# A fused attention and expert kernel: the row maxima of a group are taken together, normalizations go in halves, and the second tile table comes in nine pieces

## The chip, the cores and the metric

The kernel runs on one core of a Trainium2 chip. The metric is the device time of one execution in microseconds (us), the median of several. The core has a matrix engine (PE, with its weight load PEld), VectorE (DVE), ScalarE (ACT), GpSimd (POOL) and SyncE (SP); each runs its own instructions strictly in their order and waits for the others by semaphores.

## The reference

```python
x = x + attn(_layernorm(x))              # x (2, 2048, 128), one head of 64
    qkv = einsum("bnd,ed->bne", x, w_qkv); sim = einsum("bid,bjd->bij", q, k) * scale
    attn = softmax(where(causal, sim, -max)); out = einsum("bij,bjd->bid", attn, v)
    return einsum("bnd,od->bno", out, w_out) + b_out
x = x + ffn(_layernorm(x))               # 8 experts, F = 512
    logits = xf @ gate_w; top_w, top_idx = top_k(logits, 2); top_w = softmax(top_w)
    combine = zeros((t, e)).at[arange(t)[:, None], top_idx].add(top_w)
    h = gelu(einsum("td,edf->tef", xf, w1) + b1)        # exact gelu
    y = einsum("tef,efd->ted", h, w2) + b2; out = einsum("ted,te->td", y, combine)
```

The kernel computes only the two chosen experts of a token. It sorts tokens by expert into tiles of 128 rows.

## The kernel before

**Attention** goes over 8 groups G0 to G7 of 512 query rows, which are 4 tiles of 128 rows; G0 to G3 are the first sequence and G4 to G7 the second. The front of a group is a string of stages. LN1: VectorE takes `bn_stats` of 4 tiles (L602), aggregates them (L608) and adds epsilon (`veps`, L613), and POOL takes the root (`rstd`, L464). NORM1: VectorE writes the normalized tiles `xn` (L671). XT: PE transposes them (L965) and ACT copies them out as `xT` (L513). QP, KP, VP: PE makes Q, K and V (L971, L975); ACT rounds Q and K to the high halves `q_hi` and `k_hl`, and VectorE writes what is left, the low halves `q_lo` (L682) and `k_hl` (L686). MX: PE computes scores of 128 queries by 512 keys (L986 and L989), and VectorE takes the maximum of each row (`mpart`, L695), once for each pair of tile and key group, so 4, 8, 12 or 16 times. MR: VectorE takes the maximum over the parts (`mneg`, L704), PE turns that into a row (L994), and ACT writes it into the last row of `q_lo` (L533). AS: for each block of 128 keys PE computes the scores again, now with the maximum taken off (L1009, L1010, L1013), ACT exponentiates (L540), and PE multiplies by V three steps later (L914).

**The back** of a group: OE and OP (output projection, residual, L712 and L717), LN2 and NORM2 (the same two stages as LN1 and NORM1; normalized `rows` at L734, root on POOL at L468), X2T (PE transposes, L1030), LG (logits, L1036, and the two largest on VectorE), RT (weights; `egap` is an exponential, on ACT but for the last group, where POOL takes it at L481), RK (each token's place among its expert's, L1047 to L1050, L782 to L791), SC (POOL scatters the rows to memory, two DMAs for each tile, L475).

**The tile tables** say which expert each of the 71 expert tiles belongs to. T1 and TM build the first, for 32 tiles, after G4; T2 and TM the second, for the others, after G7: small VectorE instructions (L820 to L850, `places` L641 to L644, `slots` L648 to L652, the last of which writes `vals`), one PE sum (TM, L1056), and L809 to L816. SP and VectorE read the tables by register loads; each load of eight entries is a TENSOR_LOAD on VectorE too.

**The expert tiles** B0 to B70 begin when the last attention steps end, so the back of G6 and of G7 and the second table stand among them. For a tile PE makes the first product (L940), the transpose of a later tile's rows (L927) and the second product (L953); VectorE copies out the transposed rows (`xgT`, L620), prepares the weight block (`w_st`, L626), and adds the bias and scales (`y_ring`, L633 and L636); ACT does the gelu (L576); POOL sends the result away (L484).

**What sets the order.** The list `timed` gives each stage a place on a time axis whose unit is one attention step or one expert tile. PE follows the list; ACT, VectorE and POOL follow it with a shift for each stage (`ACT_LATE`, `DVE_LATE`, `POOL_LATE`). Nothing is moved at run time. PSUM banks go round in three.

Of the kernel before, what the change touches and what calls it, by code (L numbers as in the profile page):

```python
# [5 lines left out]
def preln_attention_moe(nc, x, w_qkv, w_out, b_out, gate_w, w1, b1, w2, b2, out):  # L6
# [154 lines left out]
    with ctx:  # L161
# [252 lines left out]
        def _(pool):  # L414
# [172 lines left out]
        def _(dve):  # L587
# [12 lines left out]
            def layernorm_stats(G, stats_of, mv_of, veps_of, ready):  # L600
                for t in range(GT):
                    ins = v.bn_stats(stats_of[:, t], xs_[:, G * GT + t])  # L602
                    if t < GT - 1:
# [2 lines left out]
                link(ins)
                for t in range(GT):
                    ins = v.bn_aggr(mv_of[:, t], stats_of[:, t])  # L608
                    if t < GT - 1:
                        ins.then_inc(vec, 1)  # L610
                        links[0] += 1
                link(ins)
                v.tensor_scalar(veps_of[:, :], mv_of[:, :, 1], EPS, None, ALU.add).then_inc(ready, 1)  # L613
# [25 lines left out]
            def places():  # L639

                link(v.tensor_reduce(lowest[:, :], below[:, :], AX.X, ALU.add))  # L641
                link(v.tensor_tensor(cum8[:, :, :], incl[:, :, :], act_e[:, :].unsqueeze(1).to_broadcast((P, E, E)), ALU.mult))
# [12 lines left out]
            for stage, G, n in DVE_ORDER:
# [4 lines left out]
                if stage == "LN1":  # L660
                    dve.wait_ge(x_in[G], 16)
                    wait_count(dve, xn_ready, G)
                    wait_count(dve, rstd_ready, G)
                    layernorm_stats(G, stats, mv, veps, var_ready)
                elif stage == "NORM1":
# [4 lines left out]
                    for t in range(GT):  # L670
                        ins = v.tensor_scalar(xn[:, r, t], xs_[:, G * GT + t], mv[:, t, 0:1], rstd[:, t:t + 1],  # L671
                                              ALU.subtract, ALU.mult)
                        if t < GT - 1:
                            ins.then_inc(vec, 1)
                            links[0] += 1
                    ins.then_inc(xn_ready, 1)
# [419 lines left out]
```

## Time and profile before

| | |
|---|---|
| time, median of 3 runs | 373.45 us (373.28 to 373.62) |
| profiled execution | 371.31 us, its span 369.5 us |
| busy, share of the span | PE 86%, DVE 66%, ACT 44%, POOL 44% |
| granted TensorE clock, mean | 0.953 |

The span runs from the first to the last instruction that the profiler records, and the execution has 1.81 us around it. Attention fills the span to about 206 us, then come the expert tiles. A granted clock of 1.00 is TensorE's upper level, 2.4 GHz, and 0.50 the lower, 1.2 GHz.

### The profile page before, as it was taken

What the parts mean: (1) busy time and instruction counts of PE and PEld (TensorE: products, weight loads), DVE (VectorE), ACT (ScalarE), POOL (GpSimd) and SP (SyncE); (2) the same over time, 40 slices, a digit from 0 to 9 for tenths busy, and PEclk for the clock granted to TensorE, in tenths of its full rate; (3) what the DMA queues carried; (4) which work ended last, traced back from release to release, by engine and by line L of the source; (5) the groups of instructions that cost most, each with busy time, mean ns of one, the idle gap of its engine ahead of it and who ended that gap; (6) DMA issues with size and microseconds to landing.
All of it is one profiled execution on the core that took longest, in us unless ns stands there. A gap on an engine that the chain in (4) does not pass through costs nothing.

```text
span 369.5 us, 7964 instructions
## 1 busy us (share of the span) xinstructions
PE 317.2 (86%) x2152; PEld 246.9 (67%) x2152; DVE 242.7 (66%) x925; ACT 164.2 (44%) x450; POOL 161.7 (44%) x192
## 2 busy tenths in 40 slices
PE   1787889979979888997999899859999999999920
PEld 1455546545644544754665799759999999999920
DVE  5774847975745584877445687658666666666566
ACT  2344344234453444431433666425566665555610
POOL 6201010737406210534527377776555555555571
PEclk9999999989999999997699999969999999999975
DMA  3990000100001000000034022233213222249038
GB/s 103 296 343 29 0 0 3 38 23 29 30 0 38 22 2 1 32 29 29 23 75 107 24 61 79 73 96 101 75 52 97 72 74 75 66 134 292 27 94 246
DMA packets 39035, 27.62 MB, mean 75 GB/s; under 512 B 4703, under 2 KB 35778, under 8 KB 38994
## 3 DMA queue, kind: packets, MB, share of 16 engines
q1 hardware_dynamic: 30450, 16.56, 17.0%
q0 software_dynamic: 4320, 8.47, 6.8%
q10 hardware_dynamic: 4224, 2.10, 1.9%
q8 instruction: 19, 0.31, 0.3%
q14 instruction: 22, 0.18, 0.2%
HBM read 15.95 MB, written 11.61 MB: 75 GB/s over the span
## 4 chain that ended last, share of the span: by engine, by line
PE 69%; DVE 11%; issue 7%; POOL 4%; ACT 3%; DMA 2%; DVEq 1%; SPq 0%; ACTq 0%; POOLq 0%
PE st L940 16%; PE pv L953 15%; PE pv L914 12%; PE wk L971 4%; PE st L1009 4%; PE wk L986 4%; PE st L1010 4%; PE wk L1025 2%; PE wk L1036 2%; POOL expert_results L484 2%; DMA spare<-expert_results 1%; PE wk L965 1%; POOL dispatched_rows L475 1%; DVE xn L671 1%; PE wk L994 1%
## 5 line engine op out<-in xcount | busy, mean ns | idle before, releaser
L576 ACT ACTIVATE hT<-st,b1T 128x128 f32<-128x128 f32 x284 | 81.1, 367 | 63.2 <-PE st L940 63.0
L475 POOL DMA_INDIRECT dispatched_rows<-rows,slot x64 | 63.2, 987 | 82.0 <-DVE slot L791 65.7
L484 POOL DMA_INDIRECT expert_results<-y_ring,xg x71 | 70.7, 995 | 54.7 <-DVE y_ring L636 47.7
L940 PE MATMUL st<-xgT,w_st 128*128 128x128 f32 x568 | 77.0, 279 | 3.8 <-DVE w_st L626 2.1
L953 PE MATMUL pv<-w_sb,hT 128*128 x568 | 75.7, 277 | 0.0
L540 ACT ACTIVATE prob<-st 128x512 f32<-128x512 f32 (+1 forms) x80 | 42.6, 532 | 74.2 <-PE st L1010 46.0
L914 PE MATMUL pv<-prob,V 128*65 128x512 f32 (+3 forms) x160 | 74.6, 549 | 0.0
L940 PEld LDWEIGHTS st<-xgT,w_st 128*128 128x128 f32 x568 | 70.4, 195 | 4.6 <-DVE w_st L626 2.7
L953 PEld LDWEIGHTS pv<-w_sb,hT 128*128 128x128 f32 x568 | 69.8, 194 | 0.0
L695 DVE TENSOR_REDUCE mpart<-wk 128x1 f32<-128x512 f32 (+2 forms) x80 | 45.8, 605 | 13.3 <-PE wk L989 7.4
L986 PE MATMUL wk<-k_hl,q_hi 128*128 128x512 f32 (+2 forms) x80 | 39.3, 529 | 3.9 <-DVE mpart L695 2.2
L1009 PE MATMUL st<-q_hi,k_hl 128*128 128x512 f32 (+1 forms) x80 | 39.1, 489 | 0.0
L633 DVE TENSOR_TENSOR y_ring<-pv,b_all 128x128 f32<-128x128 f32 x71 | 20.6, 290 | 22.4 <-PE pv L953 21.8
L626 DVE COPY w_st<-w_sb 128x512 f32 x71 | 30.8, 436 | 1.1 <-issue 1.1
L1010 PE MATMUL st<-q_lo,k_h 65*128 65x512 f32 (+1 forms) x80 | 30.7, 384 | 0.0
L914 PEld LDWEIGHTS pv<-prob,V 128*65 128x65 f32 x160 | 21.1, 147 | 7.9 <-issue 1.4
L986 PEld LDWEIGHTS wk<-k_hl,q_hi 128*128 128x128 f32 x80 | 15.0, 190 | 16.2 <-issue 13.4
L464 POOL TENSOR_TENSOR rstd<-veps,mhalf 128x4 f32<-128x4 f32 x8 | 8.2, 1028 | 39.1 <-DVE veps L613 39.1
L636 DVE TENSOR_SCALAR y_ring<-y_ring,xg 128x128 f32<-128x128 f32 x71 | 21.0, 296 | 2.5
L1009 PEld LDWEIGHTS st<-q_hi,k_hl 128*128 128x128 f32 x80 | 16.2, 203 | 5.7 <-issue 3.0
L1010 PEld LDWEIGHTS st<-q_lo,k_h 65*128 65x128 f32 x80 | 16.0, 200 | 3.9 <-issue 2.8
L620 DVE COPY xgT<-st 128x128 f32<-128x128 f32 x36 | 10.5, 290 | 11.9 <-PE st L927 10.7
(176 smaller groups left out, 377.4 us busy)
## 6 DMA issues: line engine op xcount, KB each, us to landing
xg<-dispatched_rows SPq DMA_DIRECT2D x71, 65.0 KB, 2.2
w_sb<-in_L_ffn_w_dram SPq DMA_DIRECT2D x16, 256.0 KB, 6.1
xs_<-in_L_attn_x_dram SPq DMA_DIRECT2D x8, 256.0 KB, 5.4
out_dram<-xs_ ACTq DMA_DIRECT2D x8, 256.0 KB, 2.8
expert_results<-y_ring,xg POOLq DMA_INDIRECT x71
dispatched_rows<-rows,slot POOLq DMA_INDIRECT x64, 2.3
rows<-expert_results SPq DMA_DIRECT2D x4, 256.0 KB, 5.1
prob<-expert_results SPq DMA_DIRECT2D x4, 256.0 KB, 5.1
```

The source lines that it names most:

```text
L475: g.indirect_dma_start(out=disp, out_offset=bass.IndirectOffsetOnAxis(ap=slot[:, r, k, n:n + 1], axis=0), in_=rows[:, r, n, k, :], in_offs ...
L484: g.indirect_dma_start(out=ys, out_offset=bass.IndirectOffsetOnAxis(ap=goes_to[:, n % XG], axis=0), in_=y[:, n % UN, :], in_offset=None, b ...
L540: a.activation(prob[:, s % PR, 0:width], st[s % BR][:, 0:width], ACT.Exp, scale=SCALE).then_inc(probs_ready, 1)
L576: ins = a.activation(hT[:, k % HR, c * P:(c + 1) * P], h_ps[half][:, i * P:(i + 1) * P], ACT.Gelu, bias=b1T[:, bass.ds(e * FC + c, 1)])
L626: v.tensor_copy(w1_st[:, k % WR, :], w1_sb[:, bass.ds(e, 1), :].rearrange("p a f -> p (a f)")).then_inc(w1_ready, 1)
L695: v.tensor_reduce(mpart[:, t, c:c + 1], ps[:, 0:width], AX.X, ALU.max).then_inc(bank_dve, 1)
L914: t_.matmul(pv[G % 2][0:DH + 1, q0:q0 + w], V[:, values_at(G, kb), :], prob[:, s % PR, 0:w], start=(n == 0), stop=(n == len(blocks) - 1)). ...
L940: ins = t_.matmul(h_ps[half][:, i * P:(i + 1) * P], w1_st[:, k % WR, c * P:(c + 1) * P], xgT[:, k % XR], start=True, stop=True)
L953: ins = t_.matmul(pv[k % 2][:, 0:D], hT[:, k % HR, c * P:(c + 1) * P], w2_sb[:, bass.ds(e, 1), c].rearrange("p a d -> p (a d)"), start=(c ...
L986: ins = t_.matmul(ps[:, 0:width], q_hi[:, G % QR, t * P:(t + 1) * P], k_hl[:, k0:k0 + width], start=True, stop=(c < g))
L1009: t_.matmul(o[:, 0:w], k_hl[:, k0:k0 + P], q_hi[:, G % QR, q0:q0 + w], start=True, stop=False)
L1010: ins = t_.matmul(o[:, 0:w], k_h1[:, k0:k0 + P], q_lo[:, G % QR, q0:q0 + w], start=False, stop=not diagonal)
```

## The change

The four edits change orders, and split four kinds of stage; no arithmetic is added or left out. `DVE_LATE` of MR becomes -0.64 (0.36 less `MR_GAP`), so that VectorE's maximum over the parts stands right behind the last of the parts; the low halves of Q and K move later (0.2 to 0.7, 0.64 to 0.85). LN1 and LN2 become two parts, three `bn_stats` and then the last one with the aggregation; NORM1 and NORM2 become two parts of two tiles. LN2 gets statistics of its own, `stats2`. T2 goes from four to nine pieces. The places of the stages on the axis change too (the constants in the first lines and `BACK_GAPS`, `LAST_GAPS`).

```diff
-    PACE, XT_GAP, MX_GAP, LN1_LEAD, NORM1_GAP, MR_GAP, AS_GAP, OE_EARLY = 0.58, 0.0, 0.0, 8.09, 1.06, 1.0, 0.62, 0.5
-    BACK = (("OP", 0), ("OP", 1), ("LN2", 0), ("NORM2", 0), ("X2T", 0), ("LG", 0), ("RT", 0), ("RK", 0))
-    TABLE_PARTS = 4
+    PACE, XT_GAP, MX_GAP, LN1_LEAD, NORM1_GAP, MR_GAP, AS_GAP, OE_EARLY = 0.56, 0.45, 0.2, 8.6, 1.9, 1.0, 0.62, 0.5
+    HALF = 0.5
+    BACK = (("OP", 0), ("OP", 1), ("LN2", 0), ("LN2", 1), ("NORM2", 0), ("NORM2", 1), ("X2T", 0), ("LG", 0), ("RT", 0), ("RK", 0))
+    TABLE_PARTS = 9
...
-    DVE_LATE = {"QP": 0.2, "KP": 0.64, "MX": 0.35, "MR": 0.32, "OP": 0.32, "LG": 0.32, "RT": 0.27,
+    DVE_LATE = {"QP": 0.7, "KP": 0.85, "MX": 0.35, "MR": 0.36 - MR_GAP, "OP": 0.32, "LG": 0.32, "RT": 0.27,
...
-        timed += [(ln, 1, ("LN1", G, 0)), (norm, 1, ("NORM1", G, 0))]
+        timed += [(ln + HALF * n, 1, ("LN1", G, n)) for n in range(2)]
+        timed += [(norm + HALF * n, 1, ("NORM1", G, n)) for n in range(2)]
...
-    timed += [(end + 0.8 + n, 3, ("T2", NG - 1, n)) for n in range(TABLE_PARTS - 1)]
-    timed += [(end + 4.5, 3, ("TM", NG - 1, 0)), (end + 6.0, 3, ("T2", NG - 1, TABLE_PARTS - 1))]
+    timed += [(end + 0.8 + n + (1.5 if n >= TABLE_PARTS - 3 else 0), 3, ("T2", NG - 1, n)) for n in range(TABLE_PARTS)]
+    timed += [(end + 0.8 + TABLE_PARTS - 2.2, 3, ("TM", NG - 1, 0))]
...
-                elif stage == "LN2":
+                elif stage == "LN2" and n == 1:
                     pool.wait_ge(var2_ready, G + 1)
...
+            def layernorm_stats(G, part, stats_of, mv_of, veps_of, ready):
+                for t in range(GT - 1) if part == 0 else (GT - 1,):
+                    v.bn_stats(stats_of[:, t], xs_[:, G * GT + t]).then_inc(vec, 1)
+                    links[0] += 1
+                if part == 1:
+                    dve.wait_ge(vec, links[0])
+                    for t in range(GT):
+                        v.bn_aggr(mv_of[:, t], stats_of[:, t]).then_inc(vec, 1)
+                    links[0] += GT
+                    dve.wait_ge(vec, links[0])
+                    v.tensor_scalar(veps_of[:, :], mv_of[:, :, 1], EPS, None, ALU.add).then_inc(ready, 1)
+
+            def normalize(into, G, part, means, roots, ready):
+                for t in (2 * part, 2 * part + 1):
+                    ins = v.tensor_scalar(into[t], xs_[:, G * GT + t], means[:, t, 0:1], roots[:, t:t + 1],
+                                          ALU.subtract, ALU.mult)
+                    if t < GT - 1:
+                        ins.then_inc(vec, 1)
+                        links[0] += 1
+                if part == 1:
+                    ins.then_inc(ready, 1)
...
-                elif stage == "T2" and n == 2:
-                    slots(TABLE - N1).then_inc(vals_ready, 1)
-                elif stage == "T2":
+                elif stage == "T2" and n == 4:
+                    slots(TABLE - N1)
+                elif stage == "T2" and n == 5:
+                    values(TABLE - N1).then_inc(vals_ready, 1)
+                elif stage == "T2" and n == 6:
```

The first place is in VectorE's program around the row maxima of G5. `mpart` and `mneg` are the maxima, `q_lo` and `k_hl` the low halves of the next group, G6, `stats` to `veps` the layer norm of G7, and `rsum` the output projection of G3. Before:

```order
L695 TENSOR_REDUCE mpart<-wk 128x1 x7
L682 TENSOR_TENSOR q_lo<-wk,q_hi 64x512
L704 TENSOR_REDUCE mneg<-mpart 128x4
L686 TENSOR_TENSOR k_hl<-wk,k_hl 64x512
L602 BN_STATS stats<-xs_ 128x6 x4
L608 BN_AGGR mv<-stats 128x2 x4
L613 TENSOR_SCALAR veps<-mv 128x4
L712 RECIPROCAL rsum<-wk 128x2
```

and now:

```order
L707 TENSOR_REDUCE mpart<-wk 128x1 x8
L716 TENSOR_REDUCE mneg<-mpart 128x4
L605 BN_STATS stats<-xs_ 128x6 x3
L694 TENSOR_TENSOR q_lo<-wk,q_hi 64x512
L605 BN_STATS stats<-xs_ 128x6
L610 BN_AGGR mv<-stats 128x2 x4
L613 TENSOR_SCALAR veps<-mv 128x4
L698 TENSOR_TENSOR k_hl<-wk,k_hl 64x512
L724 RECIPROCAL rsum<-wk 128x2
```

`mneg` has passed `q_lo`, and three of the four statistics stand in front of `q_lo`. It is the same at G1, G2, G4 and G6; at G0 `mneg` stands where it stood, behind the low halves, at G3 the parts still have half a normalization between them and at G7 the first table (T1) still stands ahead of `mneg`. In the same move the `bn_stats` of G3 and G7 have left the place ahead of the Q and K of G2 and G6.

At the same place PE's program has the transposes of `xn` (XT), the steps AS, the sum `wk<-ident_r,mneg` (MR) and the products with `wqT` and `wkT` (QP and KP). Before:

```order
L965 MATMUL wk<-ident,xn 128x128 x4
L971 MATMUL wk<-xT,wqT 128x512
L1009 MATMUL st<-q_hi,k_hl 128x256
L1010 MATMUL st<-q_lo,k_h 128x256
L1013 MATMUL st<-mask_kq,ident_b 128x128
L914 MATMUL pv<-prob,V 65x128
L994 MATMUL wk<-ident_r,mneg 65x128 x4
L971 MATMUL wk<-xT,wkT 128x512
L975 MATMUL wk<-wvT,xT 128x64 x4
```

and now:

```order
L981 MATMUL wk<-ident,xn 128x128 x4
L1025 MATMUL st<-q_hi,k_hl 128x384
L1026 MATMUL st<-q_lo,k_h 128x384
L1029 MATMUL st<-mask_kq,ident_b 128x128
L930 MATMUL pv<-prob,V 65x256
L1010 MATMUL wk<-ident_r,mneg 65x128 x4
L987 MATMUL wk<-xT,wqT 128x512
L1025 MATMUL st<-q_hi,k_hl 128x256
L1026 MATMUL st<-q_lo,k_h 128x256
L1029 MATMUL st<-mask_kq,ident_b 128x128
L930 MATMUL pv<-prob,V 65x128
L987 MATMUL wk<-xT,wkT 128x512
```

MR stood behind QP and now stands ahead of it, and one step AS stands between XT and MR where none stood between XT and QP.

The second place is in POOL's program at the end of attention: scatters of G5 and G6 (`dispatched_rows`), results of the first tiles (`expert_results`), the root for the LN2 of G7 (`rstd`) and the `egap` of G7. Before:

```order
L475 DMA dispatched_rows<-rows,slot 65664x130 x6
L484 DMA expert_results<-y_ring,xg 8192x128 x2
L475 DMA dispatched_rows<-rows,slot 65664x130 x2
L484 DMA expert_results<-y_ring,xg 8192x128
L468 TENSOR_TENSOR rstd<-veps,mhalf 128x4
L475 DMA dispatched_rows<-rows,slot 65664x130 x2
L484 DMA expert_results<-y_ring,xg 8192x128
L475 DMA dispatched_rows<-rows,slot 65664x130 x2
L484 DMA expert_results<-y_ring,xg 8192x128 x6
L481 TENSOR_TENSOR egap<-euler,gap 128x4
L484 DMA expert_results<-y_ring,xg 8192x128
```

and now:

```order
L478 DMA dispatched_rows<-rows,slot 65664x130 x8
L487 DMA expert_results<-y_ring,xg 8192x128 x2
L478 DMA dispatched_rows<-rows,slot 65664x130 x2
L487 DMA expert_results<-y_ring,xg 8192x128
L478 DMA dispatched_rows<-rows,slot 65664x130 x2
L471 TENSOR_TENSOR rstd<-veps,mhalf 128x4
L487 DMA expert_results<-y_ring,xg 8192x128 x7
L484 TENSOR_TENSOR egap<-euler,gap 128x4
L487 DMA expert_results<-y_ring,xg 8192x128 x2
L478 DMA dispatched_rows<-rows,slot 65664x130 x2
L487 DMA expert_results<-y_ring,xg 8192x128
```

The root stood behind eight scatters and three results; now it stands behind twelve scatters and three results, that is behind all scatters of G6. `egap` stands behind ten results in both.

The third place is in VectorE's program in the expert tiles: `past` and `vals` are the `slots` of the second table, the other rows a tile's work (a row ISA is a register instruction of it). Before:

```order
L641 TENSOR_REDUCE lowest<-below 128x1
L642 TENSOR_TENSOR cum<-incl,act_e 128x64
L643 TENSOR_REDUCE cend<-cum 128x8
L644 SCALAR_TENSOR_TENSOR place<-cend,lowest,act_e 128x8
L341 TENSOR_LOAD tile_expert
L620 COPY xgT<-st 128x128
L626 ISA
L626 COPY w_st<-w_sb 128x512
L633 ISA
L633 TENSOR_TENSOR y_ring<-pv,b_all 128x128
L636 TENSOR_SCALAR y_ring<-y_ring,xg 128x128
L648 TENSOR_TENSOR past<-tile_no,place 128x320
```

and now:

```order
L656 TENSOR_REDUCE cend<-cum 128x8
L657 SCALAR_TENSOR_TENSOR place<-cend,lowest,act_e 128x8
L630 COPY xgT<-st 128x128
L636 ISA
L636 COPY w_st<-w_sb 128x512
L643 ISA
L643 TENSOR_TENSOR y_ring<-pv,b_all 128x128
L646 TENSOR_SCALAR y_ring<-y_ring,xg 128x128
L661 TENSOR_TENSOR past<-tile_no,place 128x320
L663 TENSOR_TENSOR past<-past,row_of 128x320
L630 COPY xgT<-wk 128x128
L636 ISA
```

`places` and `slots` had one tile between them, and now have a tile after `cend` and `place`; another stands before `vals`, which comes after these rows.

At the start of the program, three statistics of G1 now stand between the two halves of G0's normalization. The PE sum TM of the second table stood behind the tile B14 and now stands behind B18.

## Rows read from the trace of the kernel before

**Rows 1.** The page, part 1: busy us, share of the span, instructions.

```profile
PE 317.2 (86%) x2152; PEld 246.9 (67%) x2152; DVE 242.7 (66%) x925; ACT 164.2 (44%) x450; POOL 161.7 (44%) x192
```

**Rows 2.** What PE waited for, 20 to 200 us: total, times, longest.

```profile
PE wk L994 <- DVE mneg L704: 12.6, 8, 2.4
PE wk L971 <- ACT xT L513: 2.3, 3, 0.8
PE wk L986 <- DVE mpart L695: 2.2, 3, 1.0
```

**Rows 3.** Timeline at MR of G2: start, length, instruction, idle before and releaser.

```profile
50.44 0.68 DVE L682 TENSOR_TENSOR q_lo<-wk,q_hi 64x512 fp32r<-64x512 f32 x1 [1.33 <-PE wk L971]
51.05 0.15 DVE L704 TENSOR_REDUCE mneg<-mpart 128x4 fp32r<-128x12 f32 x1
51.34 0.43 PE L994 MATMUL wk<-ident_r,mneg 128*65 128x128 f32 x4 [1.62 <-DVE mneg L704]
```

**Rows 4.** Timeline, PE's MR of G0, G3 and G7.

```profile
22.44 0.43 PE L994 MATMUL wk<-ident_r,mneg 128*65 128x128 f32 x4 [0.93 <-DVE mneg L704]
...
77.85 0.43 PE L994 MATMUL wk<-ident_r,mneg 128*65 128x128 f32 x4 [2.37 <-DVE mneg L704]
...
171.38 0.67 PE L994 MATMUL wk<-ident_r,mneg 128*65 128x128 f32 x4 [2.11 <-DVE mneg L704]
```

**Rows 5.** Busy time by stretch: PE, PEld, DVE, ACT, POOL, then clock, DMA, GB/s.

```profile
66.00:78.00 12.00, 9.63 (x46) 5.11 (x45) 10.23 (x38) 3.08 (x7) 7.87 (x9) 1.00 0.11 34
160.00:171.40 11.40, 9.29 (x60) 5.05 (x58) 9.63 (x44) 3.30 (x8) 2.90 (x4) 1.00 0.05 18
174.00:180.00 6.00, 6.00 (x18) 4.30 (x17) 4.42 (x23) 2.07 (x4) 1.25 (x2) 0.50 0.03 11
245.00:249.00 4.00, 4.00 (x19) 4.00 (x20) 1.38 (x5) 1.25 (x4) 3.09 (x4) 0.50 0.48 125
```

**Rows 6.** Timeline: the maxima of G2 and G6, G7's statistics, G6's `q_lo`.

```profile
38.27 0.47 PE L986 MATMUL wk<-k_hl,q_hi 128*128 128x512 f32 x1 [1.04 <-DVE mpart L695]
...
121.41 0.68 DVE L682 TENSOR_TENSOR q_lo<-wk,q_hi 64x512 fp32r<-64x512 f32 x1 [3.22 <-ACT q_hi L518]
...
125.11 0.87 DVE L602 BATCH_NORM_STATS2 stats<-xs_ 128x6 f32<-128x128 f32 x4
...
132.72 0.47 PE L986 MATMUL wk<-k_hl,q_hi 128*128 128x512 f32 x1 [0.84 <-DVE mpart L695]
```

**Rows 7.** Timeline at the start of the program.

```profile
7.84 1.11 DVE L671 TENSOR_SCALAR xn<-xs_,mv,rstd 128x128 f32<-128x128 f32 x4 [2.17 <-POOL rstd L464]
9.01 1.11 PE L965 MATMUL wk<-ident,xn 128*128 128x128 f32 x4 [0.52 <-DVE xn L671]
9.19 0.87 DVE L602 BATCH_NORM_STATS2 stats<-xs_ 128x6 f32<-128x128 f32 x4 [0.23 <-DMA xs_<-in_L_attn_x_dram]
```

**Rows 8.** Timeline around the LN2 of G7, among the expert tiles.

```profile
217.45 1.16 POOL L468 TENSOR_TENSOR rstd<-veps,mhalf 128x4 f32<-128x4 f32 x1
218.65 1.28 DVE L734 TENSOR_SCALAR rows<-xs_,mv,rstd 128x128 f32<-128x128 f32 x4 [0.19 <-POOL rstd L468]
220.21 0.96 POOL L475 DMA_INDIRECT dispatched_rows<-rows,slot  x1 [0.30 <-issue]
221.38 0.60 PE L1030 MATMUL wk<-ident,rows 128*128 128x128 f32 x4
```

**Rows 9.** Timeline around the second table.

```profile
233.92 0.17 DVE L767 TENSOR_SCALAR veps<-egap 128x4 f32<-128x4 f32 x1 [2.71 <-POOL egap L481]
236.36 1.16 PE L940 MATMUL st<-xgT,w_st 128*128 128x128 f32 x8 [1.55 <-DVE w_st L626]
244.88 0.62 PE L1056 MATMUL wk<-vals,ones_f 128*128 128x40 f32 x2 [3.95 <-DVE vals L652]
```

**Rows 10.** Busy time by stretch: the second table, then L940 alone in later tiles.

```profile
232.75:253.21 20.46, 14.71 (x106) 14.17 (x105) 13.77 (x61) 6.94 (x25) 15.39 (x16) 0.83 0.36 95
...
256.00:350.00 94.00, 52.50 (x399) 48.24 (x397) 1.00 0.35 97
```

More of the change, by code:

```diff
@@ L202, in preln_attention_moe @@
         stats = sb("stats", [P, GT, 6])
+        stats2 = sb("stats2", [P, GT, 6])
         mv = sb("mv", [P, GT, 2])
@@ L459, in _ @@
                 r = G % 2
-                if stage == "LN1":
+                if stage == "LN1" and n == 1:
                     pool.wait_ge(var_ready, G + 1)
@@ L598, in _ @@
             v.memset(k_h1[DH:DH + 1, :].bitcast(f32), 1.0).then_inc(consts0, 1)
-            def layernorm_stats(G, stats_of, mv_of, veps_of, ready):
-                for t in range(GT):
-                    ins = v.bn_stats(stats_of[:, t], xs_[:, G * GT + t])
+            def layernorm_stats(G, part, stats_of, mv_of, veps_of, ready):
[13 more added lines that the diff above has]
+                                          ALU.subtract, ALU.mult)
                     if t < GT - 1:
@@ L605, in layernorm_stats @@
                         links[0] += 1
[L606 to L613, printed above, removed]
+                if part == 1:
+                    ins.then_inc(ready, 1)
             def take_rows(k):
@@ L637, in weigh, with places_sum, places @@
                                 ALU.mult).then_inc(y_ready, 1)
-            def places():
+            def places_sum():
                 link(v.tensor_reduce(lowest[:, :], below[:, :], AX.X, ALU.add))
                 link(v.tensor_tensor(cum8[:, :, :], incl[:, :, :], act_e[:, :].unsqueeze(1).to_broadcast((P, E, E)), ALU.mult))
+            def places():
                 link(v.tensor_reduce(cend[:, :], cum8[:, :, :], AX.X, ALU.add))
@@ L660, in _ @@
                 if stage == "LN1":
[L661 to L664, printed above, removed]
+                    if n == 0:
+                        dve.wait_ge(x_in[G], 16)
+                    else:
+                        wait_count(dve, xn_ready, G)
+                        wait_count(dve, rstd_ready, G)
+                    layernorm_stats(G, n, stats, mv, veps, var_ready)
                 elif stage == "NORM1":
@@ L669, in _ @@
                         dve.wait_ge(bank_full, item("XT", G - 2))
[L670 to L676, printed above, removed]
+                    normalize([xn[:, r, t] for t in range(GT)], G, n, mv, rstd, xn_ready)
                 elif stage == "QP":
@@ L732, in _ @@
                         dve.wait_ge(sent[r], 16 * TOP * GT * (G // 2))
-                    for t in range(GT):
-                        ins = v.tensor_scalar(rows[:, r, t, 0, 0:D], xs_[:, G * GT + t], mv2[:, t, 0:1],
-                                              rstd2[:, t:t + 1], ALU.subtract, ALU.mult)
-                        if t < GT - 1:
-                            ins.then_inc(vec, 1)
-                            links[0] += 1
-                    ins.then_inc(x2n_ready, 1)
+                    normalize([rows[:, r, t, 0, 0:D] for t in range(GT)], G, n, mv2, rstd2, x2n_ready)
                 elif stage == "LG":
@@ L840, in _ @@
                     link(v.tensor_copy(levels[:, :], levels_i[:, :]))
+                elif stage == "T2" and n == 7:
                     each = levels[:, :].unsqueeze(2).to_broadcast((P, NG, E))
```

15 lines of the change are left out of this document (11 added, 4 removed).

## The prediction

> **What bounds the kernel now.** I read the busy shares first. PE is busy 86% of the span, VectorE 66% [rows 1], so PE sets the time as long as it isn't made to wait, and a change that only reorders the others can give back no more than PE's idle time and what PE loses at the lower clock. So I went on to what PE waits for. From 20 to 200 us one line is far above the rest: the sum MR waits for `mneg`, 12.6 us in eight groups; the Q and K products wait 2.3 us for `xT`, and the maxima's scores 2.2 us for the reduction that frees their bank [rows 2]. The reader is to see in the timeline of G2 why `mneg` is late: it takes 0.15 us, but stands on VectorE behind `q_lo`, which waits 1.33 us for PE's Q product and takes 0.68 us itself [rows 3]. PE's own work therefore has to come first, and PE then waits for it.
>
> Not all eight are alike. At G3 the 12 us before MR hold 10.23 us of VectorE work, at G7 11.4 us hold 9.63 [rows 5]: there VectorE is simply full, and PE waits 2.37 and 2.11 us [rows 4] for a queue, not for an order. Those two waits have a second price. In 174 to 180 us, behind the second, PE was busy throughout and the granted clock was 0.50, the 1.2 GHz level; in 245 to 249 us, behind a wait of 3.95 us [rows 9], it was 0.50 again [rows 5].
>
> Among the expert tiles I read the windows: the first products of later tiles run at 399 matmuls in 94.00 us, eight to a tile, so 94.00 x 8 / 399 = 1.89 us a tile. Around the second table six tiles take 20.46 us [rows 10]. Six at 1.89 and 0.4 for the TM sum would be 11.7, so 8.8 us are lost there.
>
> **The change part by part.**
>
> *Maxima at once.* `mneg` passes `q_lo` at G1, G2, G4, G5 and G6. There PE waited 12.6 - 2.37 - 2.11 - 0.93 = 7.2 us (G0, G3, G7 taken off [rows 2, 4]). Now PE has the transposes XT (1.11 us at the start of the program [rows 7]) and a step AS between its last score and MR, and `mneg` needs the last reduction and 0.15 us. That is covered, so +7.2; the bounds are 0 and 7.2. At G0, `mneg` stays where it was: 0.
>
> *XT earlier.* The step AS between XT and QP hides ScalarE's copy of `xT`: +2.3 [rows 2], bounds 0 and 2.3.
>
> *Statistics of G3 and G7.* They stood among the maxima of G2 and G6, 0.87 us for four at 125.11, with the aggregation behind them, and PE's scores then waited 1.04 and 0.84 us for a reduction [rows 6]. Now they go into the idle time ahead of `q_lo`; at G6's that was 3.22 us [rows 6], which hides them. +1.9, bounds 0 and 1.9.
>
> *Low halves later.* `q_lo` is queued behind `mneg` and three statistics, some 0.15 + 0.65 us, but it waits for PE's QP in any case, and that comes later too. I cost it at nothing; without that cover it would be 0.8 us a group, for whoever waits for the next group's maxima.
>
> *G3 and G7.* The order changes but the work is the same and VectorE is full, so the wait only moves to the next thing that PE wants of VectorE: 0, bounds -1.5 and, if both waits and the slow stretches behind them went, about +6 (2.37 + 2.11, and half of three microseconds).
>
> *Start.* The second half of G0's normalization now stands behind three statistics of G1, and these wait for G1's load: before, they began at 9.19 us, released by the DMA [rows 7]. Three take 0.65, two normalizations 0.55, so XT starts at about 10.4 and not at 9.01. PE has nothing else to do: -1.4, bounds -1.5 and 0.
>
> So attention should come to 7.2 + 2.3 + 1.9 - 1.4 = +10.0.
>
> *The root for G7's LN2.* It now stands behind four more scatters. One takes 0.96 and 0.30 us of issue [rows 8], so four are 5.0 us. On the other side the ranks of G6 are two places earlier in the list, so the first scatters can leave in a time in which POOL has nothing to do. Bounds 0 and 5.0; I take 2.7. The root then runs at 217.45 + 2.7 = 220.15 and ends 1.16 later; the normalization, 1.28 us, now has a tile's vector work between its halves (the work of a tile that I put at 1.05, an estimate from copies and scalings of 0.28 to 0.42 us that overlap), so it ends at about 223.7. PE's transposes started at 221.38 [rows 8], so they are 2.4 us late, and behind them on PE stand all the tiles. -2.4, bounds -5.0 and 0.
>
> *The clock there.* Waits of 2.37, 2.11 and 3.95 us were each followed by a stretch at 0.50. I expect one here: four to five microseconds at half rate lose about half, -2.2, bounds -3.0 and 0. The Trainium skill, TensorE: Matmul & The Clock Gate, section HAM oscillation, says that waits for input between bursts of matmuls let the clock fall back, so that the next burst starts slowly; it speaks against this new wait, and the waits of rows 4 and 9 agree. By it the stretch is lost, as in the sum here; without it the time would be 2.2 us less.
>
> *`egap`.* PE waited 1.55 us for `w_st` because VectorE waited 2.71 us for POOL's `egap` [rows 9]. POOL loses its scatters between the results earlier and so is less behind: +1.5, bounds 0 and 1.6.
>
> *Second table in nine pieces.* Of the 8.8 us, 7.2 are left. PE waited 3.95 us for `vals`, and then ran at 0.50 [rows 5, 9]; VectorE was busy for 13.77 of 20.46 us [rows 10]. With pieces of at most about 1 us, a tile leaves VectorE 1.89 - 1.05 = 0.8 us, so that it gets behind by little at a time and PE no longer stands for a whole piece. I leave 2.0 us for what doesn't fit: +5.2, bounds 0 and 7.2. The table is ready two to four tiles later; its first user is tile 32, so nothing waits for that.
>
> Expert tiles: -2.4 - 2.2 + 1.5 + 5.2 = +2.1. Together +12.1 us. The profiled execution, 371.31 us, would be 359.2. The median of the runs is 373.45, so the profiled one lies 0.6% under it; I carry the difference, not the ratio: 373.45 - 12.1 = 361.4.
>
> **The rivals.**
>
> (a) *VectorE is nearly full in more groups than G3 and G7*, and the waits only move to its next result, the maxima or the low halves. For it: the two windows of rows 5. Against it: VectorE's idle 3.22 and 1.33 us in front of `q_lo` at G6 and at G3's `q_lo` [rows 3, 6]. Attention then gives about 4 instead of 10: 367.4.
>
> (b) *It gets slower because of the low halves.* PE's first score of the next group needs `q_lo` and `k_hl`. If these are late by 2.0 us in each of six groups, 12 us are gone and the gain with them; that is the point from which it decides. As at G3 and G7, the clock would then fall as well, some 1.5 us each time in perhaps half of them: 361.4 + 12 + 4.5 = 377.9. Against it: VectorE's cost there is 0.8 us more, not 2.
>
> (c) *The waits at G3 and G7 go too*, because MR gets cover or the slow stretches shrink: +6, 355.4. The windows of rows 5 speak against it.
>
> (d) *The edit does not act where it costs*: `mneg` passes `q_lo`, but the reduction ahead of it is late by as much, and the second table's loss sits in its register loads, not in its pieces. Then what is left is 2.3 for `xT` and 1.5 for `egap` against 1.4 at the start and 2.4 at the root: 0.0, so 373.4.
>
> **How the numbers follow.** I give the forecast 0.58, (a) 0.24, (c) 0.07, (b) 0.07, (d) 0.04. The forecast's own range, from its bounds, is 357 to 365.5. The range reaches into (a) and stops short of (b), (c) and (d): 356.5 to 368.5. A measurement of this kernel can tell about 0.2% from no change, 0.75 us. The forecast, (a) and (c) are faster, 0.89; (d) is half within that, half slower or faster; (b) is slower. So 0.89 faster, 0.03 the same, 0.08 slower.
>
> **What would show it.** Right: PE's wait for `mneg` is left at G0, G3 and G7 only; PE's first transposes start at 10.4; POOL's root for G7's LN2 runs some 2 to 3 us later against the first tile, PE waits for `rows` there, and the clock is 0.50 behind it; PE's wait for `vals` is under 1 us and six tiles there take about 14 us. Wrong: waits for `mpart` or `k_hl` of a microsecond in each group, (a) or (b); a clock of 1.00 behind 171 us, (c); a wait for `vals` as before, (d).

## The result, and the profile after

The changed kernel takes 352.12 us (median, 350.24 to 355.73) where the kernel before took 373.45: the ratio is 0.941, 95% interval 0.937 to 0.945. In a second comparison it was 0.945 (0.940 to 0.951). Executions of one kernel differ by some microseconds together with their mean granted clock (the changed kernel 350.1 to 350.5 at 0.984, 352.7 at 0.975), so below ratios to the kernel before on the same chip are compared, and medians only beside them.

The profiled execution took 352.41 us with a span of 350.6. The page's parts 1 and 2 answer to [rows 1]:

```profile
PE 310.5 (89%) x2152; PEld 243.2 (69%) x2152; DVE 242.0 (69%) x925; ACT 164.3 (47%) x450; POOL 161.3 (46%) x192
...
PEclk9998999999999999999999899999999999999985
```

PE is busy 6.7 us less with the same 2152 instructions, and the clock is what differs: the row holds two slices at 8 ahead of the end, where the kernel before had 8, 7, 6 and 6:

```profile
PEclk9999999989999999997699999969999999999975
```

The waits of PE from the start to 262 us, in the changed kernel (total, times, longest):

```profile
PE wk L1046 <- DVE rows L617: 6.2, 5, 2.3
PE st L956 <- ACT hT L579: 1.9, 1, 1.9
PE wk L1010 <- DVE mneg L716: 1.8, 2, 0.9
PE wk L981 <- DVE xn L617: 1.7, 1, 1.7
PE wk L987 <- ACT xT L516: 1.6, 2, 0.8
PE wk L1002 <- DVE k_hl L698: 0.9, 1, 0.9
PE st L1025 <- ACT q_lo L536: 0.9, 2, 0.7
...
PE st L956 <- DVE w_st L636: 0.3, 1, 0.3
```

and in the same view of the kernel before, beside `mneg`'s 12.6 and `mpart`'s 2.2 [rows 2]:

```profile
PE wk L1056 <- DVE vals L652: 3.9, 1, 3.9
PE wk L971 <- ACT xT L513: 3.9, 5, 0.8
PE st L940 <- DVE w_st L626: 2.1, 3, 1.6
PE st L940 <- ACT hT L576: 1.2, 1, 1.2
...
PE wk L965 <- DVE xn L671: 0.5, 1, 0.5
...
PE wk L1030 <- DVE rows L734: 0.5, 1, 0.5
```

The whole lists, without the wait for `ident_b` at the start that both have, add up to 29.0 us before and 16.9 after: 12.1 us less waiting. The rest of the 18.9 us between the two spans is PE's busy time, 6.7 us less for the same instructions, and that goes with the clock. I looked through both spans in steps of 2 us; the granted clock was below 0.97, ahead of the last tiles, only in these stretches (length, then the busy times of PE, PEld, DVE, ACT and POOL, the clock, the DMA's share, GB/s), before:

```profile
78.00:84.00 6.00, 6.00 (x44) 4.32 (x44) 3.87 (x31) 3.04 (x7) 1.45 (x2) 0.72 0.09 25
170.00:182.00 12.00, 10.62 (x32) 7.44 (x33) 7.29 (x34) 3.45 (x6) 5.91 (x7) 0.57 0.09 28
242.00:250.00 8.00, 5.12 (x25) 5.15 (x26) 4.68 (x16) 1.25 (x4) 6.17 (x7) 0.57 0.42 112
```

and after (the third row shows a stretch at full clock):

```profile
24.00:30.00 6.00, 5.73 (x28) 3.74 (x27) 4.90 (x11) 1.70 (x4) 0.00 (x0) 0.72 0.73 234
...
192.00:198.00 6.00, 5.48 (x34) 5.51 (x35) 2.13 (x9) 2.83 (x11) 3.56 (x4) 0.72 0.13 44
208.00:214.00 6.00, 3.69 (x34) 3.53 (x33) 4.37 (x16) 2.23 (x7) 4.25 (x5) 1.00 0.19 61
```

One minus the clock, times the length, is at most what a stretch costs (less where PE was waiting within it): 1.7 + 5.2 + 3.4 = 10.3 before, 1.7 + 1.7 = 3.4 after, so up to 6.9 us, close to the 6.7 us of busy time. Waits and clock together are 19.0 of 18.9.

The clock's part is not a chance of these two profiles: the mean granted clock of the changed kernel's eleven executions in both comparisons is 0.974 to 0.984, and that of the kernel before in its 48 executions on four chips 0.936 to 0.967, with one at 0.977.

The rows of the timeline that answer to [rows 4, 7 to 9] (start, length, instruction, idle before and its releaser):

```profile
10.20 1.12 PE L981 MATMUL wk<-ident,xn 128*128 128x128 f32 x4 [1.72 <-DVE xn L617]
...
71.91 0.63 PE L1046 MATMUL wk<-ident,rows 128*128 128x128 f32 x4 [1.69 <-DVE rows L617]
75.83 0.43 PE L1010 MATMUL wk<-ident_r,mneg 128*65 128x128 f32 x4
...
160.32 0.42 PE L1010 MATMUL wk<-ident_r,mneg 128*65 128x128 f32 x4 [0.84 <-DVE mneg L716]
...
192.52 1.65 PE L956 MATMUL st<-xgT,w_st 128*128 128x128 f32 x8 [1.87 <-ACT hT L579]
...
207.10 1.04 POOL L471 TENSOR_TENSOR rstd<-veps,mhalf 128x4 f32<-128x4 f32 x1
208.18 0.60 DVE L617 TENSOR_SCALAR rows<-xs_,mv,rstd 128x128 f32<-128x128 f32 x2 [2.65 <-POOL rstd L471]
...
210.92 0.63 PE L1046 MATMUL wk<-ident,rows 128*128 128x128 f32 x4 [2.31 <-DVE rows L617]
...
236.30 0.31 PE L1072 MATMUL wk<-vals,ones_f 128*128 128x40 f32 x2
```

`mneg` is waited for at G0 and G7 only. At G3 the wait stands at X2T of G1 (1.69 us, in place of 2.37 at MR). At X2T of G7 PE waits 2.31 us for `rows`, the new wait that was forecast; the clock there is 1.00 (208 to 214 us above). The wait for `vals` is gone.

### The profile page after: what moved, and what is told of

It is laid out like the page before. It is cut to its first block, busy times and chain, and to the rows that moved or that the text cites. A ratio compares the mean times of both kernels' runs of the same rounds, so it can differ in the third digit from the quotient of the medians.

```text
span 350.6 us, 7990 instructions
## 1 busy us (share of the span) xinstructions
PE 310.5 (89%) x2152; PEld 243.2 (69%) x2152; DVE 242.0 (69%) x925; ACT 164.3 (47%) x450; POOL 161.3 (46%) x192
## 4 chain that ended last, share of the span: by engine, by line
PE 72%; DVE 13%; issue 6%; POOL 4%; SPq 1%; ACT 1%; DVEq 1%; DMA 1%; ACTq 0%; POOLq 0%
PE st L956 15%; PE pv L969 15%; PE pv L930 13%; PE wk L1002 5%; PE wk L987 5%; PE st L1025 4%; PE st L1026 4%; PE wk L1052 2%; PE wk L991 2%; DVE mpart L707 2%; PE wk L1041 2%; DVE rows L617 2%; POOL expert_results L487 1%; PE wk L1046 1%; PE wk L981 1%
## 5 line engine op out<-in xcount | busy, mean ns | idle before, releaser
L956 PEld LDWEIGHTS st<-xgT,w_st 128*128 128x128 f32 x568 | 69.5, 193 | 3.2 <-issue 2.1
L930 PE MATMUL pv<-prob,V 128*65 128x512 f32 (+3 forms) x160 | 71.4, 528 | 0.0
L1025 PE MATMUL st<-q_hi,k_hl 128*128 128x512 f32 (+1 forms) x80 | 37.2, 466 | 0.9 <-ACT q_lo L536 0.9
L1026 PE MATMUL st<-q_lo,k_h 65*128 65x512 f32 (+1 forms) x80 | 29.3, 367 | 0.0
L930 PEld LDWEIGHTS pv<-prob,V 128*65 128x65 f32 x160 | 20.1, 140 | 7.4 <-issue 0.8
L467 POOL TENSOR_TENSOR rstd<-veps,mhalf 128x4 f32<-128x4 f32 x8 | 8.2, 1030 | 32.9 <-DVE veps L613 32.9
L1025 PEld LDWEIGHTS st<-q_hi,k_hl 128*128 128x128 f32 x80 | 15.3, 191 | 6.4 <-issue 3.1
L471 POOL TENSOR_TENSOR rstd<-veps,mhalf 128x4 f32<-128x4 f32 x8 | 8.3, 1032 | 21.4 <-DVE veps L613 21.4
L630 DVE COPY xgT<-st 128x128 f32<-128x128 f32 x36 | 10.5, 291 | 10.8 <-PE st L943 9.1
```

What stands on the lines that cost most here:

```text
L930: t_.matmul(pv[G % 2][0:DH + 1, q0:q0 + w], V[:, values_at(G, kb), :], prob[:, s % PR, 0:w], start=(n == 0), stop=(n == len(blocks) - 1)). ...
L956: ins = t_.matmul(h_ps[half][:, i * P:(i + 1) * P], w1_st[:, k % WR, c * P:(c + 1) * P], xgT[:, k % XR], start=True, stop=True)
L1025: t_.matmul(o[:, 0:w], k_hl[:, k0:k0 + P], q_hi[:, G % QR, q0:q0 + w], start=True, stop=False)
L1026: ins = t_.matmul(o[:, 0:w], k_h1[:, k0:k0 + P], q_lo[:, G % QR, q0:q0 + w], start=False, stop=not diagonal)
```

## The experiments

Two theories. **Clock theory**: what the forecast lacks is time at the lower clock; the waits at G3 and G7 need only go or move for the slow stretches to go. **Queue theory**: the waits themselves, VectorE's queue being emptied by the halves, make it.

### The front's places

front_back undoes in the changed kernel the constants of the front and the three shifts; front_alone puts them alone into the kernel before.

```diff
-... = 0.56, 0.45, 0.2, 8.6, 1.9, 1.0, 0.62, 0.5
+... = 0.58, 0.0, 0.0, 8.6, 1.9, 1.0, 0.62, 0.5
-    DVE_LATE = {"QP": 0.7, "KP": 0.85, "MX": 0.35, "MR": 0.36 - MR_GAP, "OP": 0.32, "LG": 0.32, "RT": 0.27,
+    DVE_LATE = {"QP": 0.2, "KP": 0.64, "MX": 0.35, "MR": 0.32, "OP": 0.32, "LG": 0.32, "RT": 0.27,
```

> The changed kernel with the places of a group's front and VectorE's lateness as they were before (PACE, XT_GAP, MX_GAP, and DVE_LATE of QP, KP and MR). Queue theory: the maxima's waits at G1, G2, G4, G5, G6 (7.2 us) and the xT waits (2.3) come back, and nothing else: 352.1 + 9.5 = 361.6. Clock theory: waits of 2 us and more at G3 and G7 come back too, each with a stretch at 0.50 behind it, 4 to 6 us more: 366 to 368.

> The kernel before with the front's constants and the three numbers of DVE_LATE of the change, and whole normalizations, four table pieces and the back as before. If the front makes nearly all of it: 12 to 15 us faster than before, and the wait for vals with the slow stretch behind it (4 + 3.4 us) still there. If halves and the front only act together: waits at G3 and G7, 5 to 8 us faster.

front_back: ratio 1.001 (0.995 to 1.008) to the kernel before. So without the front nothing of the gain is left, though the nine pieces are still in it, and it is slower than either theory had it (361.6, or 366 to 368; its median is 372.0). Its waits for `mneg` are 13.5 us, and at G3, where `mneg` now stands behind the halves and the logits of G1, it is worse than before; the row of MR, and the window behind it:

```profile
81.92 0.51 PE L1010 MATMUL wk<-ident_r,mneg 128*65 128x128 f32 x4 [2.95 <-DVE mneg L716]
...
82.00:94.00 12.00, 11.32 (x50) 6.97 (x51) 4.40 (x26) 4.66 (x9) 3.72 (x4) 0.57 0.04 12
```

front_alone: ratio 0.977 (0.971 to 0.982), 8 to 9 us faster, not 12 to 15. The waits for `mneg` fell to 2.3 us as expected, but there is a wait of the start that neither theory named, and twenty slow microseconds behind it:

```profile
17.46 0.44 PE L986 MATMUL wk<-k_hl,q_hi 128*128 128x128 f32 x1 [2.36 <-DVE k_hl L686]
...
16.00:36.00 20.00, 17.59 (x60) 11.43 (x61) 9.40 (x20) 5.95 (x11) 0.00 (x0) 0.57 0.65 198
```

The later place of K's low half puts `k_hl` of G0 behind the normalization of G2. front_kp moves that one instruction back:

```diff
+ ... - (1.2 if late and part == ("KP", 0, 0) else 0)
```

> front_alone with the low half of K of G0 ahead of G2's normalization, the one instruction for which PE waited 2.36 us there. If that wait and the stretch at 0.57 behind it (16 to 36 us, at most 8.6) are what front_alone lacks: 8 to 11 us faster than front_alone, some 352, though the normalizations are whole and the second table in four pieces. If halves and table are needed: 2.4 us faster, 359.

Ratio 0.959 (0.953 to 0.964), by the ratios 6.7 us faster than front_alone, under the 8 to 11 and well above 2.4. So most of the gain is there with whole normalizations and four pieces. What separates front_kp (median 355.4) from the changed kernel (350.4 in the second comparison) is not shown in full: it still waits for `vals` (4.0 us) and `w_st` (2.0), but has no wait of 2.31 us at X2T of G7, and all its waits together are 2.5 us more (19.4 against 16.9); behind `vals` stands a slow stretch (230 to 240 us, at most 3.4), which the changed kernel does not have.

### One instruction at G3 and at G7

mr_alone changes one number in the kernel before, which moves `mneg` at G3, G4 and G7 only; g3_only and g7_only each move one of them.

```diff
-... "MR": 0.32,
+... "MR": 0.36 - MR_GAP,
```

> The kernel before with one number changed, DVE_LATE of MR. That moves mneg at three groups only: at G3 ahead of four normalizations (1.28 us), at G4 ahead of G2's small instructions, at G7 ahead of the ranks and the first half of the first table (about 2.9 us). Clock theory: the waits of 2.37 and 2.11 us shrink to about 1.1 and 0, the slow stretches behind them (78 to 82 and 171.4 to 181 us, which cost some 1.4 and 4.8) vanish: 1.3 + 0.6 + 2.1 + 6.2 = 10 us, 363.5. Queue theory: VectorE is full, its work comes back as waits at the next places, and the clock matters little: 2 to 4 us, 370.

> The kernel before with mneg of G7 alone moved, ahead of the ranks of G4 and the first half of the first table; nothing else. Clock theory: the wait of 2.11 us goes and the slow stretch at 170 to 182 us with it, 5 to 6 us faster than before. Queue theory: VectorE's later results take up a part of the wait, X2T of G5 some 0.9 us: 1.2 us faster, the stretch still there.

> The kernel before with mneg of G3 alone moved, ahead of four normalizations; nothing else. Clock theory: the wait of 2.37 us falls to about 0.7 and the slow stretch at 78 to 84 us goes, 3 us faster than before. Queue theory: 0 to 1.5 us, the stretch still there or elsewhere.

mr_alone: ratio 0.976 (0.959 to 0.992), 9 us for one number, or 3 to 15 by the interval. Its waits (20 to 200 us), and the two stretches that were slow before:

```profile
PE wk L994 <- DVE mneg L704: 7.7, 7, 1.7
...
PE wk L1030 <- DVE rows L734: 1.4, 2, 0.9
...
78.00:84.00 6.00, 6.00 (x43) 3.91 (x42) 5.11 (x36) 3.98 (x8) 2.68 (x3) 1.00 0.07 22
164.00:176.00 12.00, 10.50 (x51) 6.24 (x50) 8.59 (x42) 5.30 (x10) 7.74 (x8) 1.00 0.10 34
```

`mneg`'s waits fell by 4.9 us, 0.9 came back at `rows` and 0.4 at the first table's `vals`; the clock is 1.00 in both stretches. All waits together fell by 3.5 us (29.0 to 25.5) and PE's busy time by 6.6 (317.2 to 310.6). That is the clock theory's reading.

g7_only: ratio 0.986 (0.979 to 0.994), 5 us. MR of G7 has no wait, X2T of G5 waits 0.89 and the first table's sum 0.4, so 0.8 us of waiting is gone, as the queue theory said, and the clock from 170 to 182 us is 1.00 in place of 0.57, as the clock theory said:

```profile
170.00:182.00 12.00, 10.52 (x67) 6.47 (x66) 9.36 (x44) 4.97 (x10) 6.94 (x8) 1.00 0.09 28
```

This profiled execution took 369.4 us, 4 us more than the four shortest (365.2 to 365.3): it has two slow stretches that the kernel before did not show (26 to 32 and 204 to 208 us, at most 1.7 each) and a slow start, which cost some 3 us (last section).

g3_only: ratio 0.996 (0.992 to 1.000), 1.3 us and not 3. The times do not set the two apart, though: on the same chip the medians are 366.1 for g3_only and 366.7 for g7_only, beside a kernel before whose executions ran from 365.07 to 376.93 (median 371.1). The wait fell from 2.37 to 0.71. But in g7_only, where that wait is still 2.37, the profiled execution shows no slow stretch behind it at all, and in g3_only the stretch after G7's wait of 2.11 lost 3.4 us rather than 5.2. So the same wait is not always followed by the same stretch.

### Putting a wait back at G7

mneg7_late, in the changed kernel: `mneg` of G7 behind one projection and the slots of the first table.

```diff
+ ... + (1.3 if late.get("MR", 0) < 0 and part == ("MR", 7, 0) else 0)
```

> The changed kernel with mneg of G7 alone moved behind G5's first output projection and the slots of the first table, some 2.2 us of VectorE work, so that PE's wait at MR of G7 is about 3.0 us and not 0.84. Clock theory: 2.2 us of waiting and then some 9.6 us at 0.50, which cost 4.8: 352.1 + 7 = 359. Queue theory: the 2.2 us alone, or less where VectorE gives them back: 353.5 to 354.5.

Ratio 0.958 (0.944 to 0.972). PE's wait is 2.88 us, and the 1.11 us at X2T of G5 are gone. Two executions took 354.3 and 354.4 us at a mean clock of 0.974, two 359.0 and 359.1 at 0.965. The profiled one is of the latter kind and slow behind the wait:

```profile
165.77 0.67 PE L1010 MATMUL wk<-ident_r,mneg 128*65 128x128 f32 x4 [2.88 <-DVE mneg L716]
...
164.00:172.00 8.00, 6.23 (x20) 4.53 (x21) 4.08 (x21) 1.78 (x3) 3.83 (x4) 0.57 0.08 26
216.00:220.00 4.00, 4.00 (x22) 4.00 (x23) 1.39 (x5) 1.84 (x5) 2.03 (x2) 0.59 0.32 98
```

The second row of clocks is a slow stretch behind a wait of 2.32 at X2T of G7, the wait that had none in the changed kernel. The 354.3 is the queue theory's number, the 359.0 the clock theory's. What the 4.7 us between the two pairs are is not shown: only one of the four was profiled, its two stretches are worth at most 3.4 and 1.6 us, and it also had a slow start, with MR of G0 at 26.88 us in place of 23.80.

All 17 profiles together show more than this pair. PE's wait at MR of G7 is 1.55 us or more in four of them (the kernel before, g3_only, front_back, mneg7_late), and a slow stretch that costs at most 1.7 to 5.2 us follows in each; in the other 13 it is 0.84 us at most, and none follows. So at G7 the stretch comes and goes with the wait. At X2T of G7 that does not hold: a wait of 2.31 to 2.33 us stands in seven profiles, and a slow stretch follows in three.

### The halves

whole sets `HALF` to 0 and adds the gaps of the second halves to the first.

> The changed kernel with the statistics and the normalizations whole again, at the place of their first half. If the halves are what emptied VectorE's queue at G3 and G7: waits above 2 us there, slow stretches behind them, 357 to 360. If the places of mneg and MR did it: XT at the start 1.2 us earlier, X2T at G3 about 0.6 us later, no slow stretch: 351 to 352.5.

Ratio 0.950 (0.939 to 0.961), inside the changed kernel's second interval (0.940 to 0.951); median 352.7. X2T at G3 waits 1.87 us in place of 1.69, X2T at G7 1.00 in place of 2.31, since no tile stands between the halves. No slow stretch was expected, but the profiled execution has one behind X2T at G3, and another at 18 to 24 us; those of the changed kernel at 24 to 30 and 192 to 198 us are not there:

```profile
74.00:78.00 4.00, 4.00 (x14) 1.98 (x13) 0.94 (x3) 0.78 (x3) 1.92 (x2) 0.58 0.15 50
```

The halves gain nothing that could be measured; the queue theory in this form falls.

### The second table

table_back joins the nine pieces to the four of before, with TM at its place.

> The changed kernel with the pieces of the second table joined to the four of before, and TM at its place of before. Forecast's step: the wait for vals of about 4 us and the slow stretch behind it come back, 5.2 to 7 us: 357.5 to 359. Rival, that the loss sat in the register loads: within 1 us of 352.1.

Ratio 0.959 (0.947 to 0.971), too wide to size it. From tile 13 to tile 19 the profiled execution takes 14.7 us (220.05 to 234.71) where the changed kernel takes 12.1 (222.32 to 234.40) and the kernel before took 20.5 [rows 10]. (The sum TM lies within these tiles in the first and the last of the three and behind them in the changed kernel; counted to tile 20 they are 16.6, 14.1 and 22.8.) So the pieces are worth 2.4 to 2.6 us here and not 5.2; executions at about the same clock say the same (352.6 and 352.8 us at 0.981 and 0.982, the changed kernel 350.1 to 350.5 at 0.984). The wait for `vals` does not come back, and no slow stretch; the loss is waits for `w_st`:

```profile
224.68 1.16 PE L956 MATMUL st<-xgT,w_st 128*128 128x128 f32 x8 [0.68 <-DVE w_st L636]
227.96 1.16 PE L956 MATMUL st<-xgT,w_st 128*128 128x128 f32 x8 [1.12 <-DVE w_st L636]
230.85 1.13 PE L956 MATMUL st<-xgT,w_st 128*128 128x128 f32 x8 [0.45 <-DVE w_st L636]
```

The 4 us at `vals` stand in all kernels here that also have the wait of 1.55 us behind `egap` (the kernel before, mr_alone, front_alone, front_kp, g3_only, g7_only) and in none without it. That VectorE was already behind when the table began would explain it; no run moved `egap` alone.

### The root of G7's LN2, and the ranks of G6

root_early moves the last two scatters of G6 behind three results; rk6_late puts the ranks of G6 behind the first product of tile 0.

```diff
+ ... * t + (4.0 if G == NG - 2 and t >= 2 else 0), 2, ("SC", G, t)) ...
```

```diff
+            timed.append((end + (1.8 if G == NG - 2 and part == "RK" else 0), 2, (part, G, n)))
```

> The changed kernel with the last two scatters of G6 moved behind three results, so that POOL takes the root for G7's LN2 four DMAs earlier. If the scatters ahead of the root make X2T of G7 wait, its wait of 2.31 us goes: 352.1 - 2.3 = 349.8. If VectorE or the ring of results only moves it, no change, or up to 1.5 us later egap and ranks: 352 to 353.

> The changed kernel with the ranks of G6 behind the first product of tile 0, as before the change. If the ranks are what covers or uncovers PE's wait for the first gelu: the wait of 1.87 us falls to about 1.4, the stretch at 0.57 behind it may go (1.6 us), but the scatters of G6 start later: 350 to 352. If the slow stretch has another cause: 352 to 353.

root_early: ratio 0.948 (0.938 to 0.958), no difference that could be measured. The wait of 2.31 us at X2T is gone, but 2.0 us of waits for `w_st` are there in place of 0.3, as `egap` now stands behind the scatters: the rival's reading. rk6_late: ratio 0.966 (0.956 to 0.976), slower than the changed kernel and not the 350 to 352 that were expected (median 357.9). The first gelu's wait falls to 1.17 us and no slow stretch follows it, but POOL idles for the ranks, and the root comes later still:

```profile
195.59 0.95 POOL L478 DMA_INDIRECT dispatched_rows<-rows,slot  x1 [9.50 <-DVE slot L797]
...
213.13 1.09 PE L1046 MATMUL wk<-ident,rows 128*128 128x128 f32 x4 [6.93 <-DVE rows L617]
```

So the earlier ranks of the change cost 0.7 us at the gelu and save 4.6 at the root.

### The start, and a version with both

start_back makes the normalization of G0 whole; start_kp also puts the low half of K of G0 ahead of G2's normalization; best adds the last scatters of G6 behind `egap`.

```diff
-        timed += [(norm + HALF * n, 1, ("NORM1", G, n)) for n in range(2)]
+        timed += [(norm + HALF * n * (G > 0), 1, ("NORM1", G, n)) for n in range(2)]
```

> The changed kernel with the normalization of G0 whole, ahead of the statistics of G1. XT starts at 9.0 us and not at 10.2, and as PE has nothing else to do, 352.1 - 1.2 = 350.9. If the statistics of G1 then hold up XT of G1, nothing: 352.1.

> The changed kernel with the normalization of G0 whole and the low half of K of G0 ahead of G2's normalization. If the low halves late cost at G0: XT of G1 at 17.4 us and MR of G0 at 22.5, the wait for k_hl of 0.9 to 1.7 us gone, 1.2 us faster than the changed kernel. If the start costs nothing: no change.

> start_kp, and the last two scatters of G6 behind egap, so that neither the root of G7's LN2 nor egap stands behind them: the wait of 2.31 us at X2T of G7 goes and no wait for w_st comes back. 1.2 + 2.3 = 3.5 us faster than the changed kernel, some 348.5. If the scatters last hold up tile 32 or the results' ring: no gain, or slower.

> The changed kernel once more, beside the kernel before on the same chip. Clock theory: executions fall on levels some 1.7 us or a multiple of it apart, by how many slow stretches they have, and the gain over the kernel before is 16 to 19 us, of which some 7 are slow stretches that are gone. Queue theory: one level, and the clock's share the same in every execution.

start_back: ratio 0.953 (0.943 to 0.964), no gain. The first transposes start at 9.01 us, but PE then waits 1.70 us for `k_hl`, and XT of G1 is at 18.57 (18.68 in the changed kernel), by then at the lower clock (16 to 26 us, at most 3.4). after_again: ratio 0.945 (0.940 to 0.951), 20 us, more than the 16 to 19 of the clock theory. Its executions are not at one level (five at 350.06 to 350.49, one at 352.72, one at 355.79), and the two lie 2.3 and 5.4 us above, not in steps of 1.7. start_kp: ratio 0.945 (0.939 to 0.950). The profiled execution of start_kp has XT of G1 at 17.44, 1.2 us earlier, and no slow stretch ahead of the last tiles:

```profile
9.01 1.11 PE L981 MATMUL wk<-ident,xn 128*128 128x128 f32 x4 [0.52 <-DVE xn L617]
...
17.44 0.61 PE L981 MATMUL wk<-ident,xn 128*128 128x128 f32 x4
```

Its executions at a mean clock of 0.984 took 348.96 to 348.99 us, those of the changed kernel at 0.984 took 350.06 to 350.49: 1.1 to 1.5 us. Over all executions the intervals overlap. best: ratio 0.941 (0.935 to 0.947); X2T of G7 has no wait and `w_st` 0.6 us. It was expected 3.5 us faster than the changed kernel, and its median is 349.8 beside 350.4. From tile 0 to tile 23 it takes 50.6 us (191.36 to 241.94), the changed kernel 52.8 (189.41 to 242.21), each with one stretch that lost 1.7. Its shortest execution, 347.02, is the shortest of all. It beats the kernel before by 5.9%; that it beats the changed kernel the intervals do not show.

## Why the prediction was wrong

The direction was right, the size not: 361.4 was forecast, with 356.5 to 368.5. PE's waits fell by 12.1 us, which is what was forecast for everything; what failed are two steps about the clock.

**"G3 and G7. The order changes but the work is the same and VectorE is full, so the wait only moves ...: 0."** The wait did move, as said: at G3 to 1.69 us at X2T, at G7 to 0.84 at MR and 1.11 at X2T of G5. But the step took the slow stretches along with the waits, and they went: at most 1.7 + 5.2 us. mr_alone shows it with one number, 3.5 us less waiting and 6.6 us less busy time. g7_only shows it at G7 with one instruction: 0.8 us less waiting there, and 170 to 182 us at 1.00. For G7 the 17 profiles bear it out. For G3 they do so in part, since g7_only had its wait of 2.37 us and no stretch. Rival (c) had the size, +6, with a chance of 0.07, and its sign, a clock of 1.00 behind MR of G7, is what the profile shows; but it had the waits going, and they moved.

**"The clock there ... -2.2."** The wait at X2T of G7 was 2.31 us, 2.4 forecast, and the root came 10.5 us after the first product of tile 2 (207.10 and 196.57) where it had come 7.9 after (217.45 [rows 8] and 209.51): 2.6 later, 2.7 forecast. But the clock behind it stayed at 1.00. Both steps came from the same profile: three waits above 2 us, three slow stretches. The first step took the stretch to stay when its wait had moved on, the second took it to follow every such wait. The Trainium skill, TensorE: Matmul & The Clock Gate, section HAM oscillation, says of waits for DMAs between bursts of matmuls that the next burst starts slowly; its waits are about 3 to 5 us long. The traces agree with it only in part: here 2.31 and 2.37 us had a slow stretch in one execution and none in another, and 1.87 us, at the first gelu, had one in four profiled executions and none in six.

The terms of the sum, one by one, forecast and measured in the profiled executions:

- Maxima at once, 7.2: `mneg` 12.6 to 1.8, with G3 and G7 in it, while `rows` ahead of G7's took 3.4 more (3.9 after, 0.5 before): 7.4.
- `xT` 2.3: 3.9 to 1.6, 2.3. Statistics 1.9: `mpart` 2.2 to 0.
- Start -1.4: `xn` 0.5 to 1.7, -1.2. But start_back shows that this alone cannot be had back, because of the next term.
- Low halves later, 0: wrong at G0, where nothing hides it. `k_hl` is the next thing that PE needs there: a wait of 0.74 us in the kernel before, 0.90 in the changed kernel, whose start is later too, 1.70 in start_back, 2.36 in front_alone.
- The root -2.4: -2.3. `egap` and second table, 6.7: six tiles took 12.1 us in place of 20.5, 8.4, with the slow stretch of 242 to 250 us. The pieces alone are 2.4 to 2.6 of it (table_back), so the two terms were split wrongly: the 5.2 for the pieces was too much.
- Not in the sum: the first gelu's wait, 1.2 to 1.9 us, by the ranks' new place, and two slow stretches that the kernel before had not shown, at most 3.4.

That the forecast and the waits agree to a tenth is luck. The forecast had the clock in it, -2.2 at X2T and about +1.2 in the table's 5.2, of which only the 3.95 at `vals` are a wait; and it lacked waits that came, 0.7 at the first gelu and 0.9 for `q_lo` (0.3 before, 1.2 after). From 361.4 to 352.1 are 9.3 us: 6.9 are the clock, and 2.1 the difference that was carried over, since the kernel before took 2.1 us more in those three runs than in its profiled execution, and the changed kernel 0.3 less than in its own. At like clock the two kernels are about as far apart as their waits: the one execution of the kernel before at 0.977 took 365.07 us, the changed kernel at 0.978 351.83, 13.2 us less (in different comparisons). In the later comparisons the kernel before took 365.07 to 377.28 us, with medians of 369.3 to 371.3, so the 0.2% that the prediction gave a measurement was far too small.

What stays open: why a slow stretch follows a wait in one execution and not in another, at G3, at X2T of G7 and at the first gelu.

## What to carry to other kernels

Count waits and clock apart: a wait's length can be summed from rows, and term by term came out within about a microsecond here, while a slow stretch behind it is a cost that comes in some executions only, so it belongs into the range, with both signs, and not into the sum. Where a profile shows a slow stretch, a change of one instruction's place can give back more than the wait that stands ahead of it. And an instruction that is moved later in all groups alike has to be followed in the first group, where nothing else runs that could hide it.

## What the hardware showed that was not expected

A wait of 2.31 us at X2T of G7 was followed by a clock of 1.00 in the changed kernel and by 0.59 (216 to 220 us) in mneg7_late; a wait of 2.37 us at G3 by 0.72 (78 to 84 us) in the kernel before and by no slow stretch in g7_only. At MR of G0 the wait is 0.9 us in 14 profiles, and a slow stretch follows in seven of them. The length of the single wait does not decide it.

The clock's column does not show all of it. In the first 24 us PE's products also run at about half rate, for a time that differs between executions, and the column says 1.00 there. start_kp and best have the same program up to the scatters of G6, and the same score of 128 by 512 takes

```profile
17.07 0.47 PE L1002 MATMUL wk<-k_hl,q_hi 128*128 128x512 f32 x1
```

in start_kp and

```profile
17.58 0.78 PE L1002 MATMUL wk<-k_hl,q_hi 128*128 128x512 f32 x1
```

in best, where MR of G0 comes at 25.64 us in place of 22.55. The profiled executions of g7_only, front_kp and mneg7_late have this slow start as well (0.78 us for that score), those of the kernel before and of the changed kernel do not (0.47), so that their comparison is free of it. The kernel before, unchanged, took 365.07 us at a mean clock of 0.977 and 368.97 at 0.962 on one chip.
